# 1x1 products in four 32-row tiles, read from the fp16 halves in place instead of from a stacked buffer

**Profiler page.** How to read it: one execution, slowest core, us unless ns; L and a number is a source line. 1 busy time by engine, 2 the same in 40 slices (tenths; PEclk the granted TensorE clock), 3 DMA queues, 4 the chain that set the end, 5 groups by cost and what they waited for, 6 DMA issues and landing times.

```text
span 313.6 us, 9290 instructions; the slowest of 8 cores (304.9 to 313.6 us)
## 1 busy us (share of the span) xinstructions
PE 273.4 (87%) x4044; PEld 202.6 (65%) x4044; DVE 176.2 (56%) x334; ACT 179.2 (57%) x344; POOL 29.5 (9%) x44
## 2 busy tenths in 40 slices
PE   0978985999688878999969999987899989999982
PEld 0937574887677878665558556665866667666661
DVE  0688232355137976261487366997803459269944
ACT  1446373433449887478586483644846786740740
POOL 5000000111301040000000000600050000000200
PEclk9979897999998996999995899999999999999998
DMA  6999999983676593145850147509425440320015
GB/s 165 325 334 343 349 338 334 340 274 110 214 220 207 125 187 119 31 105 150 235 157 3 42 116 167 98 2 233 183 56 120 116 98 22 75 60 2 0 51 221
DMA packets 25880, 49.57 MB, mean 158 GB/s; under 512 B 3270, under 2 KB 15272, under 8 KB 23792
## 3 DMA queue, kind: packets, MB, share of 16 engines
q1 hardware_dynamic: 25080, 48.61, 54.4%
q10 hardware_dynamic: 504, 0.25, 0.3%
q0 software_dynamic: 256, 0.13, 0.2%
HBM read 30.29 MB, written 4.72 MB: 112 GB/s over the span
## 4 chain that ended last, share of the span: by engine, by line
PE 58%; DVE 17%; issue 7%; ACT 7%; DMA 6%; SPq 3%; POOL 1%; ACTq 0%; DVEq 0%; POOLq 0%
PE bank L852 20%; PE bank L842 8%; PE bank L1075 5%; PE bank L913 3%; PE bank L995 3%; DMA rotate_sb<-in_rotate 3%; PE bank L1098 3%; PE bank L979 3%; PE bank L750 3%; PE bank L1114 2%; PE bank L737 2%; DMA xs<-xl 2%; DVE o_sb L1672 2%; PE bank L800 2%; ACT xk L1263 2%
## 5 line engine op out<-in xcount | busy, mean ns | idle before, releaser
L852 PE MATMUL bank<-xk,T 128*64 128x256 f32 x768 | 100.9, 416 | 2.4 <-ACT xk L1263 1.7
L852 PEld LDWEIGHTS bank<-xk,T 128*64 128x64 f32 x768 | 61.1, 138 | 40.3 <-issue 8.5
L1309 ACT ACTIVATE qks<-bank 64x512 f32<-64x512 f32 x64 | 37.8, 591 | 27.4 <-PE bank L852 27.0
L1603 DVE TENSOR_TENSOR qks<-qks 128x512 f32<-128x512 f32 x32 | 20.5, 688 | 45.5 <-DMA qks<-qks 39.8
L842 PE MATMUL bank<-w,xs 96*128 96x48 f16 x1088 | 36.4, 192 | 6.4 <-ACT xk L1263 2.4
L842 PEld LDWEIGHTS bank<-w,xs 96*128 96x128 f16 x1088 | 34.3, 102 | 10.2 <-issue 5.3
L1263 ACT ACTIVATE xk<-bank 128x480 f32<-128x480 f32 x60 | 32.5, 573 | 10.0 <-PE bank L842 9.1
L1595 DVE COPY xk<-bank 128x480 f32<-128x480 f32 (+1 forms) x52 | 30.5, 623 | 11.0 <-PE bank L842 9.5
L737 PE MATMUL bank<-fh_sb,xt 128*128 128x128 f32 x128 | 16.6, 297 | 7.3 <-DMA xt<-in_x_by_row 7.3
L737 PEld LDWEIGHTS bank<-fh_sb,xt 128*128 128x128 f32 x128 | 16.3, 212 | 7.3 <-issue 7.3
L1075 PE MATMUL bank<-Wm,bd 128*32 128x128 f32 x512 | 17.5, 290 | 3.6 <-issue 3.4
(11 more groups left out here) (130 smaller groups left out, 363.0 us busy)
## 6 DMA issues: line engine op xcount, KB each, us to landing
Wm<-in_mix_w SPq DMA_DIRECT2D x16, 1024.0 KB, 26.9
xt<-in_x_by_row SPq DMA_DIRECT2D x8, 512.0 KB, 11.1
x<-in_x SPq DMA_DIRECT2D x8, 512.0 KB, 6.5
qks<-qks SPq DMA_DIRECT2D x64, 64.0 KB, 2.0
qks<-qks SPq DMA_DIRECT2D x32, 128.0 KB, 2.3
out_y<-x SPq DMA_DIRECT2D x7, 512.0 KB, 5.9
xs<-xl SPq DMA_DIRECT2D x8, 272.0 KB, 5.6
T<-in_toep_v SPq DMA_DIRECT2D x4, 512.0 KB, 4.8
```

The source lines that it names most:

```text
L852: last = nc.tensor.matmul(bank[to][64 * e:64 * e + 64, i * NP:(i + 1) * NP], T[:, g * GC + ch, t, :], xk[:, ch, :, t:t + PB].rearrange("p ...
L1309: last = nc.scalar.activation(dst[e][u % RING][64 * e:64 * e + 64], bank[4 + ty][64 * e:64 * e + 64, :], ACT.Copy)
L1603: last = nc.vector.tensor_tensor(KS[e][u % RING], QQ[e][u % RING], KS[e][u % RING], ALU.mult)
```

**Starting point.**

- median of 2 runs: 318.16 us (315.12 and 321.2)
- profiled execution, its own time: 315.71 us
- its span on the slowest core: 313.6 us (cores: 304.9 to 313.6)
- TensorE busy: matmuls, weight loads: 273.4 us, 202.6 us (4044 of each)
- VectorE, ScalarE, GpSimd busy: 176.2, 179.2, 29.5 us
- 1x1 products (line 842): matmuls busy, count: 36.4 us, 1088
- evictions to `xk` (lines 1263 and 1595): 32.5 us x60, 30.5 us x52
- chain that ended last, TensorE's share: 58%, of it line 842 8%

**Computes.**

```
def reference(x, w1_re, w1_im, w2_re, w2_im, q_w, q_dw, kv_w, kv_dw, ln_w, ln_b, proj_w, proj_b):
    # x: 16 x 32 x 128 x 128, float32
    x = x + fourier_layer(gn(x), w1_re, w1_im, w2_re, w2_im)    # rfft2, 2 x 32 x 32 modes mixed over channels, irfft2
    n = gn(x)                                                   # each channel of an image: mean 0, variance 1
    q  = depthwise3x3(conv1x1(n, q_w), q_dw)                    # 32 channels
    kv = depthwise7x7(conv1x1(n, kv_w), kv_dw)                  # 64 channels: k, v
    k, v = kv[:, :32], kv[:, 32:]
    o = ifft2(fft2(patches8x8(q)) * fft2(patches8x8(k))).real   # patch by patch
    o = layernorm_over_channels(o) * ln_w + ln_b
    return x + conv1x1(o * v, proj_w) + proj_b
```

**Patch.**

`xs` and its transfers go. `xh` and `xl` get three rows above and five below each row quarter, kept for the whole kernel; the edge rows are copied from the neighbouring quarter across partitions, by VectorE for image 0 (`dve_edges`) and by GpSimd for image 1 (`pool_edges`). The sum of three products is now made by three accumulating matmuls of 32 rows each, for the four quarters in turn, each quarter with its own PSUM bank; a round uses four banks and the next round the other four. The fill of three of the tables' banks moves from ScalarE to VectorE, the loads of `x1[1]` no longer stand behind those of `xs`, and `xh` of image 1 waits for the second pass instead of an inverse product.

```diff
-XR = PS * (RB - 1) + WR
+XR = HQ + WR - PS
-WIN = RB * TILES
+WIN = RB // HL * TILES
-FILLS = -(-WIN // PER)
+ROUNDS = -(-WIN // PER)
+FILLS = HL * ROUNDS
-PW_BANK = (2, 3, 1, 0)
-PW_NEXT_BANK = (6, 4, 2, 3)
+PW_BANK = ((4, 5, 6, 0, 2, 3, 1, 7), (2, 3, 1, 0, 4, 5, 6, 7))
+PW_NEXT_BANK = (6, 4, 2, 3, 1, 0, 7, 5)
-T_DVE = [1]
+T_DVE = [1, 11, 13, 15]
...
-        w16 = sb(ctx, "w16", [3 * C, NCH], F16)
+        w_hi = sb(ctx, "w_hi", [P, NCH], F16)
+        w_lo = sb(ctx, "w_lo", [P, NCH], F16)
...
-        xs = sb(ctx, "xs", [3 * C, TILES, XR, PS], F16)
+        xh = sb(ctx, "xh", [P, TILES, XR, PS], F16)
+        xl = sb(ctx, "xl", [P, TILES, XR, PS], F16)
...
+        def edges(t):
+            above = [(slice(2 * C, 4 * C), slice(0, 2 * C)), (slice(C, 2 * C), slice(2 * C, 3 * C))]
+            return ([(t[to, :, 0:PAD, :], t[frm, :, HQ:HQ + PAD, :]) for to, frm in above] +
+                    [(t[to, :, PAD + HQ:XR, :], t[frm, :, PAD:PAD + XR - PAD - HQ, :]) for frm, to in above])
...
-        def sp_xs(sp, b, d):
...
+        def pool_edges(pool):
+            pool.wait_ge(xh_made, 4)
+            pool.wait_ge(xl_made, 2)
+            pool.wait_ge(xl_made_pool, 1)
+            for n, (to, frm) in enumerate(edges(xh) + edges(xl)):
+                nc.gpsimd.tensor_copy(to, frm).then_inc(edges_pool, 1)
+                pool.wait_ge(edges_pool, n + 1)
...
         def pe_pw(b, d, g, r):
-            for k, w in enumerate(range(PER * r, min(PER * r + PER, WIN))):
-                rb, p = divmod(w, TILES)
-                last = nc.tensor.matmul(pw_bank(d, r)[:, k * GC:(k + 1) * GC],
-                                        xs[:, p, PS * rb:PS * rb + WR, :].rearrange("k r c -> k (r c)"),
-                                        w16[:, g * GC:(g + 1) * GC], start=True, stop=True)
-            last.then_inc(pw_filled, 1)
+            if g == 0 and r == 0:
+                if d:
+                    pe.wait_ge(edges_pool, 8)
+                else:
+                    pe.wait_ge(edges_dve, 2)
+                    pe.wait_ge(edges_zero, 8)
+            for q in range(HL):
+                pw_bank_free(b, d, g, HL * r + q)
+            n = min(PER, WIN - PER * r)
+            for k in range(n):
+                rb, p = divmod(PER * r + k, TILES)
+                for step, (x, w) in enumerate(((xh, w_hi), (xh, w_lo), (xl, w_hi))):
+                    for q in range(HL):
+                        rows = slice(C * GROUP[q], C * GROUP[q] + C)
+                        last = nc.tensor.matmul(pw_bank(d, g, HL * r + q)[:, k * GC:(k + 1) * GC],
+                                                x[rows, p, PS * rb:PS * rb + WR, :].rearrange("k r c -> k (r c)"),
+                                                w[rows, g * GC:(g + 1) * GC], start=(step == 0), stop=(step == 2))
+                        if k == n - 1 and step == 2:
+                            last.then_inc(pw_filled, 1)
...
-                act.wait_ge(inv_filled, (i - 1) * UNITS + UNITS - 2)
+                act.wait_ge(pw_filled, G * FILLS)
...
-        def dve_xs(dve):
+        def dve_edges(dve):
             dve.wait_ge(xh_made, 2)
-            for hl in range(HL):
-                for a, z in ((0, PB), (PB, TILES)):
-                    nc.vector.tensor_copy(xs[2 * C:3 * C, a:z, PAD + hl * HQ:PAD + (hl + 1) * HQ, :],
-                                          xh[GROUP[hl] * C:(GROUP[hl] + 1) * C, a:z, :, :]).then_inc(xs_copied, 1)
+            dve.wait_ge(xl_made, 1)
+            for t in (xh, xl):
+                for to, frm in edges(t):
+                    last = nc.vector.tensor_copy(to, frm)
+                last.then_inc(edges_dve, 1)
...
             dve_xl(dve, 0)
-            dve_xs(dve)
+            dve_edges(dve)
+            dve_taps(dve, [f for f in T_DVE if f >= XH_T])
```

More of the change, by code:

```diff
@@ L92 @@
 PJ_BANK = (1, 0, 7, 5, 2, 3)
-PW_DVE = [[r for r in range(FILLS) if r % 2 == 1 and r != FILLS // 2 - 1] for g in range(G)]
+PW_DVE = [[f for f in range(FILLS) if f % 2 == 1 and f != FILLS // 2 - 1] for g in range(G)]
 PW_ACT = [[r for r in range(FILLS) if r not in PW_DVE[g]] for g in range(G)]
 N_DVE, N_ACT = sum(map(len, PW_DVE)), sum(map(len, PW_ACT))
-XS_LOADS = [4] * HL
-XS_LAST = [min(HL - 1, (PS * ((min(PER * r + PER, WIN) - 1) // TILES) + WR - 1 - PAD) // HQ) for r in range(FILLS)]
-XS_GROUP = [[hl for hl in range(HL) if (XS_LAST[r - 1] if r else -1) < hl <= XS_LAST[r]] for r in range(FILLS)]
 RING = 3
@@ L278, in build @@
         turning.close()
[L279 to L282, removed]
+        fill_sb = sb(early, "fill_sb", [P, FILL_W[-1] + 7])
+        tq, tapscale_sb, wf = (fill_sb[0:rows, a:z] for rows, a, z in zip((2 * TAPS, 2 * TAPS, P), FILL_W, FILL_W[1:]))
+        sb(early, "gap0", [P, M1 // 4 * 4 * C - FILL_W[-1] - 7])
         fh_sb = sb(early, "fh_sb", [P, 2 * NKY])
@@ L318, in build @@
         xk = sb(ctx, "xk", [P, GC, RB, TILES])
-        xs = sb(ctx, "xs", [3 * C, TILES, XR, PS], F16)
+        xh = sb(ctx, "xh", [P, TILES, XR, PS], F16)
+        xl = sb(ctx, "xl", [P, TILES, XR, PS], F16)
+        sb(ctx, "gap5", [P, TILES * PS // 2 * (PS * (RB - 1) + WR - 2 * XR)])
         x1 = [sb(ctx, f"x1_{i}", [P, PIX]) for i in range(B)]
[L323 to L327, removed]
         qks = sb(ctx, "qks", [P, 4 * RING, BANK])
-        sb(ctx, "xh_tail", [P, 8 * BANK + TILES * HQ * PS // 2 - 4 * RING * BANK])
+        sb(ctx, "gap6", [P, 8 * BANK + TILES * HQ * PS // 2 - 4 * RING * BANK])
         QQ, KS = ([[qks[:, 4 * i + 2 * k + e] for i in range(RING)] for e in range(2)] for k in range(2))
@@ L385, in build @@
         t_filled = sem("t_filled"); t_act = sem("t_act"); t_dve = sem("t_dve")
-        xs_zero = sem("xs_zero"); pads_zero = sem("pads_zero")
+        edges_zero = sem("edges_zero")
         x1_in = [[sem(f"x1_in{i}{h}") for h in range(X_HALVES)] for i in range(B)]
@@ L396, in build @@
         xh_made = sem("xh_made"); xl_made = sem("xl_made"); xl_made_pool = sem("xl_made_pool"); x1c_made = sem("x1c_made"); normal = sem("normal")
-        xs_in = [sem(f"xs_in{hl}") for hl in range(HL)]
-        xs_copied = sem("xs_copied")
+        edges_dve = sem("edges_dve"); edges_pool = sem("edges_pool")
         pw_filled = sem("pw_filled"); pw_act = sem("pw_act"); pw_dve = sem("pw_dve")
@@ L435, in x_split @@
             n, h = PS - PAD, XH_SPLIT
+            t = t[:, :, PAD:PAD + HQ, :]
             return ([(t[:, 0, :, PAD:PS], src[:, :, 0:n])] +
@@ L440, in x_split, with pw_bank, pw_bank_of @@
                     [(t[:, PB, :, 0:PAD], src[:, :, W - PAD:W])])
+        def edges(t):
+            above = [(slice(2 * C, 4 * C), slice(0, 2 * C)), (slice(C, 2 * C), slice(2 * C, 3 * C))]
+            return ([(t[to, :, 0:PAD, :], t[frm, :, HQ:HQ + PAD, :]) for to, frm in above] +
+                    [(t[to, :, PAD + HQ:XR, :], t[frm, :, PAD:PAD + XR - PAD - HQ, :]) for frm, to in above])
         def x1_part(i, j):
             return x1[i][:, 2 * BANK * j:2 * BANK * (j + 1)].rearrange("p (r s w) -> p s r w", s=2, w=W)
-        def pw_bank(d, r):
-            return bank[(PW_NEXT_BANK if d else PW_BANK)[r % 4]]
+        def pw_bank(d, g, f):
+            return bank[pw_bank_of(d, g, f)]
+        def pw_bank_of(d, g, f):
+            return (PW_NEXT_BANK if d else PW_BANK[g])[f % 8]
         def pj_bank(m, k):
@@ L543, in sp_body @@
                         "p (c t n) -> p c t n", c=ch, t=2)).then_inc(toep_in, 16)
-            if not last:
-                sp_xs(sp, b, 1)
             settle(sp)
@@ L616, in _ @@
             sp.wait_ge(joined, 2 * CHUNKS)
-            for h, landed in enumerate((y_in, basis_in[2])):
+            for h, landed in enumerate((y_in, basis_in[2], basis_in[3], x1_in[1][0])):
                 sp.wait_ge(landed, 16)
[L619 to L624, removed]
                 sp_x(sp, 1, h)
@@ L632, in pool_gn, with pool_zero @@
             nc.gpsimd.tensor_tensor(gst[:, 7:8], gst[:, 9:10], mhalf[:, 0:1], ALU.pow).then_inc(gn_std, 1)
[L634 to L642, removed]
+        def pool_zero(pool):
+            for t in (xh, xl):
+                for part in (t[:, 0, :, 0:PAD], t[:, PB, :, PAD:PS]):
+                    nc.gpsimd.memset(part, 0.0).then_inc(edges_zero, 1)
+            pool.wait_ge(edges_zero, 4)
+            for t in (xh, xl):
+                for part in (t[0:C, :, 0:PAD, :], t[3 * C:4 * C, :, PAD + HQ:XR, :]):
+                    nc.gpsimd.memset(part, 0.0).then_inc(edges_zero, 1)
+            pool.wait_ge(edges_zero, 8)
+        def pool_edges(pool):
[5 more added lines that the diff above has]
+                pool.wait_ge(edges_pool, n + 1)
         def pool_xl(pool, i):
@@ L667, in pool_residual @@
             else:
-                pool.wait_ge(xs_copied, 2 * HL)
+                pool.wait_ge(edges_dve, 2)
             nc.gpsimd.tensor_tensor(gst[:, 8:9], gst[:, 4:5], projb_sb[:, :], ALU.add).then_inc(res_bias, 1)
@@ L696, in _ @@
             pool.wait_ge(w16_chain, 3)
```

(70 more changed lines are left out.)

**Outcome.** The kernel now needs 17.3% more time.

The changed kernel takes 372.17 us (median of 11 runs, 368.17 to 385.26) against 317.23 us for the kernel before in the same comparison (10 runs): ratio 1.173, 95% interval 1.167 to 1.179. It is slower by 17%; 325 us with a range of 309 to 346 us was forecast. Now and then an execution of any of these kernels runs some per cent longer, with the cores of one die at a lower granted clock, and the ratios compare the executions without that.

A forecast was written before the change was run, and what follows sets the result against it. TensorE was taken to bound the kernel in its four 1x1 passes: 3 us x 4 = +12 us for instruction packets, less 4.5 us for the earlier start, about +7 us, so 325 us, range 309 to 346 us.

The forecast's parts named there:

- TensorE bounds the kernel here, and each pass stands between its neighbours: 1x1 products: four passes (two channel groups, two images), each between stages that can't start without its last eviction; TensorE bounds.
- The 222 and 232 pairs: Recorded weight-load and matmul pairs of two old passes, 6.82 and 7.03 us busy, read as 30.5 ns a pair.
- About 6.4 packets in a pass instead of 2.1: 1x1 passes: three times the instructions, at about 253 per instruction-queue packet, need 6.4 packets a pass instead of 2.1.
- About 1 us per packet on top of the products, 12.6 us a pass: 1x1 passes: 6.2 us of arithmetic plus 6.4 us for packets, 12.6 us a pass against some 9.5 us before.
- One pause of 1.01 us: Pause of TensorE's stream inside the old first pass, with nothing to wait for; basis for about 1 us per packet.
- The forecast of +12 us for the four passes: 1x1 products: 3 us more in each of four passes, +12 us, before subtracting 4.5 us for the earlier start.
- The arithmetic of four tiles abreast takes 6.2 us a pass: 1x1 passes: with four 32-row tiles abreast, 204 x 30.5 ns = 6.2 us, hidden under the evictions.
- The first pass starts 4 to 5 us earlier: First 1x1 pass: no wait for the xl copy into xs until 116.4 us; start near 112 us, 4 to 5 us gained.
- The strongest way to the other side: instructions keep up, 309 us: 1x1 passes: pairs four abreast, evictions bind at 8.5 us a pass, kernel 309 us; faster by over 2% had chance 0.25.
- At 24 ns a pair, 19.6 us a pass and 350 us: 1x1 passes, slow case: at 24 ns for each of 816 pairs, a pass takes 19.6 us and the kernel 350 us.

**Why the prediction was wrong.**

The main cause of the measured 17%: TensorE's instruction stream. A pass has 1632 instructions of weight loads and matmuls instead of 544, they come in packets of about 256 with 3.9 us (3.4 to 4.1) from one to the next, and so a pass takes 21 to 23 us however fast its products are. TensorE stood still for 48.8 us in such pauses, of 58.1 us by which the span grew. With only one of the three products of each window issued, in the same row tiles and banks, the kernel took as long as before the change (ratio 1.003, interval 0.996 to 1.011); with two of three it took 345.1 to 349.7 us. With 6 MB of unneeded transfers beside the first pass, the pauses between its bursts grew from 2.3 to 12 us and went back to 2.3 us when the transfers had ended; with and without them, each burst behind such a pause started 2.2 to 2.8 us after an instruction packet had begun to move.

Point by point:

- *TensorE bounds the kernel here, and each pass stands between its neighbours.* Held: the passes grew by 52.7 us and the kernel with them, by 58.1 us. The 222 and 232 pairs that the price of 30.5 ns was read from aren't all that was recorded of those passes: their first 50 or 40 pairs ran before the stretch. The price stands.
- *About 6.4 packets in a pass instead of 2.1.* Held: six packets were recorded in the first pass, and 49 instead of 32 in all.
- *About 1 us per packet on top of the products, 12.6 us a pass.* This is the step that failed, and it decided the number. One pause of 1.01 us was taken for the price of a packet. A pause is only what is left of a packet's period when its instructions have run: before the change, the 128 pairs of a packet took 128 x 30.5 ns = 3.9 us, as long as the period itself, so the stream looked free. A faster pair makes the pause longer and not the pass shorter. 6.4 x 3.9 = 25 us is the right form of the sum, an estimate from the two traces; 23.4 us were measured for the first pass, whose first 93 pairs had arrived when it began. The stretches of the second and fourth, 20.7 and 22.9 us, hold 696 pairs, since a round of 120 runs ahead of them: 5.4 packets, 21 us by the same sum. The forecast of +12 us for the four passes came out as +52.7 us. The rows were at hand in the kernel before: in the mixing stage 117 + 11 pairs with 3.36 us between them, and in the row products 150 pairs in 3.93 us, 1.10 us of pause, and the next 87.
- *The arithmetic of four tiles abreast takes 6.2 us a pass.* It came out slower: a pair followed the one before by 8.9 ns at full clock and by 10.8 ns at 1.2 GHz, and TensorE was busy 9.6 us in the first pass. That is still hidden in the 23.4 us, so this cost nothing.
- *The first pass starts 4 to 5 us earlier.* It began at 113.6 us where the first product before was at 114.8 us: about 1 us. The edge copies were done at 110.0 us, but in both kernels TensorE itself was busy with the products that fill the tables until 113.6 or 113.7 us. The copy into `xs` that ended at 116.4 us held up only a later round of the old pass: 50 pairs ran ahead of it, and TensorE then waited 0.3 us.
- *The strongest way to the other side: instructions keep up, 309 us.* They don't; even with a third of the products the kernel was no faster than before, and TensorE then waited mostly for evictions.
- *At 24 ns a pair, 19.6 us a pass and 350 us.* The nearest of the prices considered (its own terms, 317 + 4 x 10.1 - 4.5, give 353 us), and the pass came out longer: not by the price of a pair, but by 30.5 ns of supply for each.
- *Not considered: the clock.* In the first, second and fourth pass it was granted at 0.57, 0.56 and 0.60 on the mean (0.72, 0.62 and 1.00 before), so mostly at 1.2 GHz instead of 2.4. The first depthwise products behind a pass still ran slowly: 32 matmuls in 5.70 us behind the first pass, 4.13 us for the 32 of the next unit. Outside the passes this is about 6 us of the loss: all that lies there grew by 6.3 us, and the depthwise products were busy 107.8 us against 100.9. It isn't the cause of the long passes: with one product of three, six of eight cores had a mean granted clock of 0.83 to 0.84, as low as the changed kernel's 0.84 to 0.86, and the longest span was 324.9 us. Nor does it take pauses to bring it: the kernel before, with each product issued as three of 16 columns, ran its fourth pass of 816 pairs without a pause, at full clock for the first 5.5 us and then at 1.2 GHz.

The Trainium skill, in "Runtime: NRT & Kernel Launch", section "Instruction fetch mechanics", says that an engine's instruction memory is refilled in blocks of 16 KiB, 256 instructions, over a DMA queue of its own while the block before runs. The trace agrees: 0.80 MB in 49 packets, bursts of 127 pairs, and a packet that begins to move 1.1 to 1.4 us after a burst has begun. The same section says that crossing a block costs "one DMA tail-bump, mostly hidden". In these runs it was hidden where 256 instructions lasted 3.4 us or more (the products of 16 columns, 26.4 ns a pair), and 48.8 us of the changed kernel show it bare; the measurement decides.

What stays open: why a packet takes 3.9 us when the DMA engines are otherwise idle. The first pass shows its two parts, 1.1 to 1.4 us from a burst's first product to the start of the next packet and 2.2 to 2.8 us from there to the next burst, and other transfers stretch the first. What fills the two, and why a packet doesn't start earlier, no run shows. That the packets carry instructions rests on the name of their queue, on their count (32, 40, 49 and 53 packets for the kernels with more and more TensorE instructions) and on the bursts that start behind them; a run with added instructions that cost nothing themselves wasn't achieved.

**What to carry to other kernels.**

Count TensorE's instructions beside its columns: a weight load and a matmul are two, and in all traces of this case no packet of about 128 such pairs began less than 3.2 us behind the one before it; in the first pass of the changed kernel it was 3.9 us, 30.5 ns a pair. Smaller products that run abreast can't bring a stage below its number of pairs times that, so here three times as many cost more than their speed gave. When a trace shows bursts of equal count with "issue" between them, measure the period from burst to burst and not the pause, and look whether other transfers run then: they make it longer.

**What the runs showed of the hardware.**

- With four row tiles in turn, TensorE starts pairs of a 32-row weight load and a matmul of 48 columns every 8.9 ns at full clock and every 10.8 ns at 1.2 GHz (127 pairs, first start to last, in 1.12 and 1.36 us). The Trainium skill, in "TensorE: Matmul & The Clock Gate", section "Wait — 56ns, not 53.3ns?", says that matmuls never start less than about 25 ns apart, however few their columns. The trace agrees without row tiles: products of 96 rows and 16 columns started 25 ns apart at full clock and 27 ns at 1.2 GHz. With four row tiles the starts lie closer, and there the measurement decides.
- Beside 6 MB of transfers from HBM to HBM two bursts, and the instruction packets ahead of them, came 13 us apart instead of 3.9 us; in the mixing stage, with a DMA share near 1, the period was 6.8 us (3.47 us of pairs, 3.36 us of pause).
- A semaphore instruction on TensorE whose waits were over long before cost 105 ns in the kernel before (an estimate from its time), and in the changed kernel the product behind one started about 125 ns after its predecessor; a single wait that rode on a matmul cost nothing that could be measured (1.172 against 1.173).
- A lone 32 x 32 weight load ahead of a pair cost about 189 ns (an estimate from the kernel's time). The product behind it started about 250 ns after its predecessor, where products without one followed by about 10 ns; why, no run shows.
